# One common list of steps for five engines in a new order, in a two-layer graph attention kernel

**Profile.** How to read it: one execution, slowest core, us unless ns; L and a number is a source line. 1 busy time by engine, 2 the same in 40 slices (tenths; PEclk the granted TensorE clock), 3 DMA queues, 4 the chain that set the end, 5 groups by cost and what they waited for, 6 DMA issues and landing times.

```text
span 160.3 us, 2648 instructions; the slowest of 8 cores (159.2 to 160.3 us)
## 1 busy us (share of the span) xinstructions
PE 149.0 (93%) x932; PEld 92.5 (58%) x932; DVE 112.0 (70%) x238; ACT 95.5 (60%) x184; POOL 79.7 (50%) x87
## 2 busy tenths in 40 slices
PE   5999998999999889998799999999999999999870
PEld 1678877889787466576574355233323234859450
DVE  2146944698377999877769797868997341769873
ACT  3045538506845406069757797897997678967330
POOL 1000820923006804930019699979992370798930
PEclk9999999999999999999999999999999999999996
DMA  4799995000002841514306712660000000001032
GB/s 136 194 278 343 211 322 191 2 0 4 4 0 65 225 105 31 137 41 108 86 0 155 215 31 50 166 177 4 4 0 0 2 4 2 0 4 42 24 119 80
DMA packets 10045, 14.27 MB, mean 89 GB/s; under 512 B 2096, under 2 KB 6064, under 8 KB 10032
## 3 DMA queue, kind: packets, MB, share of 16 engines
q1 hardware_dynamic: 8496, 10.96, 24.0%
q0 software_dynamic: 1536, 3.15, 7.7%
HBM read 6.69 MB, written 1.05 MB: 48 GB/s over the span
## 4 chain that ended last, share of the span: by engine, by line
PE 78%; DVE 9%; ACT 8%; issue 2%; DVEq 0%; POOL 0%; POOLq 0%; ACTq 0%
PE scores L702 11%; PE misc L572 9%; PE misc L625 8%; PE denominators L737 7%; PE values L737 7%; PE misc L670 5%; PE misc L591 4%; PE misc L605 4%; PE scores L697 3%; PE misc L763 3%; PE scores L507 3%; PE values L728 2%; PE denominators L728 2%; PE misc L658 2%; ACT XNH L868 2%
## 5 line engine op out<-in xcount | busy, mean ns | idle before, releaser
L1083 DVE TENSOR_REDUCE mx<-misc 128x1 f32<-128x512 f32 x64 | 40.2, 681 | 4.7 <-PE misc L670 4.7
L436 POOL DMA_DIRECT2D KS<-K1H x32 | 16.1, 507 | 30.9 <-DVE K1L L1025 30.9
L1227 POOL TENSOR_TENSOR PR<-PR,ADJ 128x1024 f32<-128x1024 f32 x10 | 23.7, 2385 | 14.5 <-ACT PR L891 9.3
L891 ACT ACTIVATE PR<-scores 128x512 f32<-128x512 f32 x48 | 26.1, 596 | 8.0 <-PE scores L702 7.6
L702 PE MATMUL scores<-QS,KS 97*128 97x512 f32 x48 | 19.2, 463 | 0.0
L702 PEld LDWEIGHTS scores<-QS,KS 97*128 97x128 f32 x48 | 8.0, 187 | 15.6 <-ACT PR L891 7.8
L625 PE MATMUL misc<-U,P 128*128 128x257 f32 x64 | 15.2, 385 | 0.6 <-DVE X L1062 0.5
L670 PE MATMUL misc<-K1H,Q1H 32*128 32x512 f32 x64 | 13.1, 494 | 1.2 <-ACT ROWS L854 0.6
L914 ACT ACTIVATE scores<-ADJ 128x512 f32<-128x512 f32 x24 | 13.6, 612 | 0.0
L625 PEld LDWEIGHTS misc<-U,P 128*128 128x128 f32 x64 | 11.7, 189 | 3.1 <-issue 1.6
L1096 DVE TENSOR_TENSOR PR<-PR,ADJ 128x1024 f32<-128x1024 f32 x6 | 10.9, 1812 | 3.5 <-ACT PR L891 2.9
(11 more groups left out here) (172 smaller groups left out, 319.6 us busy)
## 6 DMA issues: line engine op xcount, KB each, us to landing
ADJ<-adj_t SPq DMA_DIRECT2D x2, 1024.0 KB, 12.3
KS<-K1H POOLq DMA_DIRECT2D x32, 64.0 KB, 2.3
QS<-Q1H SPq DMA_DIRECT2D x32, 64.0 KB, 2.2
P<-x_t SPq DMA_DIRECT2D x4, 256.0 KB, 7.7
X<-x SPq DMA_DIRECT2D x2, 512.0 KB, 13.9
KS<-K1L POOLq DMA_DIRECT2D x16, 64.0 KB, 2.3
QS<-Q1L SPq DMA_DIRECT2D x16, 64.0 KB, 2.4
out<-X SPq DMA_DIRECT2D x4, 256.0 KB, 2.4
```

The source lines that it names most:

```text
L436: queue.dma_start(stack[row:row + DK, PER_GROUP * group + h, :].bitcast(F32), src[part, group, :].bitcast(F32)).then_inc(loaded[g][group], ...
L891: act.activation(PR[quad % WEIGHT_BUFFERS][:, h, :], ST[n][:], ACT.Exp, scale=SCALE1).then_inc(exp_done, 1)
L1083: dve.tensor_reduce(mx1[g][:, group, h, t:t + 1], misc_bank(g, "max1", group, n)[:], AX.X, ALU.max, negate=True).then_inc(misc_drained["dv ...
L1227: pool.tensor_tensor(w, w, clipped, ALU.mult).then_inc(masked_pool, 1)
```

**Old kernel.**

| what | before |
|---|---|
| time, median of 3 (lowest to highest) | 162.68 us (162.26 to 162.91) |
| the profiled execution: its time, span of its slowest core | 162.06 us, 160.3 us |
| TensorE busy | 149.0 us (93%) |
| VectorE busy | 112.0 us (70%) |
| ScalarE busy | 95.5 us (60%) |
| GpSimd busy | 79.7 us (50%) |
| chain that ended last, by engine | PE 78%, DVE 9%, ACT 8% |

**Task.**

```python
# per graph: 512 nodes, 256 channels; adj is 512 x 512, mostly zeros
def layer0(x, adj):                      # one head of 256 channels
    q, k = x @ Wq + bq, x @ Wk + bk
    scores = where(adj == 0, -1e18, q @ k.T / sqrt(256))
    attn = where(adj == 0, 0.0, softmax(scores, axis=-1))
    return layer_norm(x + (attn @ x) @ Wc) * gamma + beta

def layer1(x, adj):                      # 8 heads of 32 channels
    q, k, v = heads(x @ Wq.T + bq), heads(x @ Wk.T + bk), heads(x @ Wv.T + bv)
    logits = q @ k.T / sqrt(32) + log(clip(adj, 1e-8))
    out = softmax(logits, axis=-1) @ v
    return layer_norm(x + out @ Wo.T + bo) * gamma + beta

out = layer1(layer0(x, adj), adj)
```

**Change tried.** Only `ORDER` changes; the steps are the same but for which masks VectorE does. VectorE has six `mask` steps in both lists: before three of graph 0 and three of graph 1, after one of graph 0 and five of graph 1; the rest go to GpSimd. Of the other moves these are the larger: the query bias products (`prepare`, `bias`) stand ahead of both halves of the first projection instead of between them; graph 1's `split` steps come later and apart; both `log` steps come earlier; graph 1's `clip` stands ahead of graph 0's `transpose` steps instead of behind them; graph 0's last `turn0` stands ahead of all of its `context0` steps; the first `seed1` stands ahead of `k1` 1; and `mrow1` of graph 0 ahead of graph 1's `stats0`.

```diff
-    (0, 'prepare', 'folded'), (0, 'split', 0), (0, 'split', 1), (0, 'q0', 0), (0, 'prepare', 'bias'), (0, 'q0', 1),
-    (0, 'u', 0), (0, 'bias'), (1, 'split', 0), (1, 'split', 1), (0, 'clip'), (0, 'u', 1), (0, 'u', 2), (0, 'u', 3),
...
-    (0, 'prepare', 'rows'), (0, 'context0', 0), (0, 'context0', 1), (1, 'bias'), (0, 'turn0', 3),
-    (0, 'context0', 2), (0, 'context0', 3), (0, 'stats0'), (1, 'q0', 0), (1, 'q0', 1), (0, 'norm0'), (1, 'u', 0),
-    (1, 'u', 1), (1, 'u', 2), (1, 'u', 3), (0, 'transpose', 0), (0, 'transpose', 1), (1, 'clip'), (1, 'floor'),
-    (1, 'score0', 0), (1, 'score0', 1), (0, 'ones_row'), (1, 'exp0', 0), (1, 'exp0', 1), (0, 'k1', 0), (0, 'q1', 0),
...
-    (1, 'context0', 0), (0, 'log'), (0, 'max1', 0, 5), (0, 'max1', 0, 6), (0, 'max1', 0, 7), (1, 'context0', 1),
-    (0, 'max1', 0, 8), (0, 'max1', 0, 9), (0, 'k1', 1), (1, 'turn0', 2), (1, 'turn0', 3), (0, 'max1', 0, 10),
-    (1, 'log'), (0, 'max1', 0, 11), (0, 'max1', 0, 12), (0, 'max1', 0, 13), (1, 'context0', 2), (0, 'max1', 0, 14),
-    (0, 'max1', 0, 15), (1, 'context0', 3), (1, 'stats0'), (0, 'mrow1', 0), (0, 'q1', 1), (0, 'seed1', 0, 0),
...
-    (1, 'residual'), (0, 'scores1', 3, 0), (0, 'mrow1', 1), (0, 'scores1', 3, 1), (0, 'mask', 2, 1),
...
-    (0, 'mask', 3, 0), (1, 'max1', 0, 12), (1, 'max1', 0, 13), (0, 'scores1', 4, 1), (0, 'values1', 1),
...
-    (0, 'denominators1', 5), (1, 'scores1', 0, 1), (0, 'mask', 7, 0), (0, 'values1', 5), (1, 'max1', 1, 12),
...
+    (0, 'prepare', 'folded'), (0, 'split', 0), (0, 'split', 1), (0, 'prepare', 'bias'), (0, 'q0', 0), (0, 'q0', 1),
+    (0, 'u', 0), (0, 'u', 1), (0, 'bias'), (0, 'u', 2), (0, 'clip'), (0, 'u', 3), (1, 'split', 0), (0, 'floor'),
+    (0, 'exp0', 0), (0, 'exp0', 1), (0, 'exp0', 2), (1, 'split', 1), (0, 'exp0', 3), (0, 'score0', 0),
...
+    (0, 'prepare', 'rows'), (0, 'turn0', 3), (0, 'context0', 0), (0, 'context0', 1), (0, 'context0', 2),
+    (0, 'context0', 3), (0, 'stats0'), (1, 'bias'), (0, 'log'), (1, 'q0', 0), (1, 'q0', 1), (0, 'norm0'),
+    (1, 'u', 0), (1, 'u', 1), (1, 'u', 2), (1, 'u', 3), (1, 'clip'), (0, 'transpose', 0), (0, 'transpose', 1),
+    (1, 'floor'), (1, 'exp0', 0), (1, 'exp0', 1), (1, 'score0', 0), (1, 'score0', 1), (1, 'log'), (0, 'k1', 0),
...
+    (0, 'max1', 0, 8), (0, 'max1', 0, 9), (0, 'seed1', 0, 0), (0, 'k1', 1), (1, 'turn0', 2), (1, 'turn0', 3),
...
+    (0, 'max1', 0, 14), (0, 'max1', 0, 15), (1, 'context0', 3), (0, 'mrow1', 0), (1, 'stats0'), (0, 'q1', 1),
...
+    (0, 'mrow1', 1), (0, 'scores1', 3, 1), (0, 'mask', 3, 1), (0, 'seed1', 4, 0), (1, 'q1', 1), (1, 'max1', 0, 8),
+    (1, 'max1', 0, 9), (1, 'max1', 0, 10), (0, 'denominators1', 1), (1, 'residual'), (0, 'scores1', 4, 0),
...
+    (1, 'mask', 3, 0), (0, 'high_output', 1), (1, 'denominators1', 0), (1, 'scores1', 2, 1), (1, 'values1', 0),
+    (1, 'scores1', 3, 0), (1, 'denominators1', 1), (1, 'mask', 3, 1), (1, 'scores1', 3, 1), (1, 'values1', 1),
...
+    (1, 'denominators1', 3), (1, 'scores1', 5, 0), (0, 'low_output', 1), (1, 'mask', 6, 0), (1, 'values1', 3),
...
```

More of the change, by code:

```diff
@@ L35 @@
 ORDER = [
-    (0, 'prepare', 'folded'), (0, 'split', 0), (0, 'split', 1), (0, 'q0', 0), (0, 'prepare', 'bias'), (0, 'q0', 1),
[5 rows of a table removed]
-    (1, 'u', 1), (1, 'u', 2), (1, 'u', 3), (0, 'transpose', 0), (0, 'transpose', 1), (1, 'clip'), (1, 'floor'),
[36 rows of a table removed]
-    (0, 'project', 2), (1, 'high_output', 0), (0, 'project', 3), (0, 'stats1', 1), (0, 'stats1', 2),
[3 rows of a table removed]
[L83 to L90, removed]
+    (0, 'prepare', 'folded'), (0, 'split', 0), (0, 'split', 1), (0, 'prepare', 'bias'), (0, 'q0', 0), (0, 'q0', 1),
[35 rows of a table added]
+    (0, 'inverse', 1), (1, 'scores1', 2, 0), (0, 'normalise', 1), (1, 'mrow1', 1), (1, 'mask', 2, 0),
[4 rows of a table added]
+    (1, 'normalise', 0), (1, 'scores1', 6, 0), (0, 'project', 0), (0, 'stats1', 0), (0, 'project', 1),
+    (1, 'inverse', 0), (1, 'scores1', 7, 0), (0, 'stats1', 1), (0, 'project', 2), (0, 'project', 3),
[5 rows of a table added]
+    (1, 'low', 0), (1, 'low', 1), (1, 'scores1', 10, 0), (1, 'ahead', 1), (1, 'project', 0), (1, 'project', 1),
+    (1, 'stats1', 0), (1, 'scores1', 11, 0), (1, 'centre', 0), (1, 'values1', 8), (1, 'values1', 9),
+    (1, 'denominators1', 9), (1, 'denominators1', 10), (1, 'mask', 11, 0), (1, 'stats1', 1), (1, 'centre', 1),
+    (1, 'inverse', 2), (1, 'values1', 10), (1, 'finish', 0), (1, 'part', 2), (1, 'part', 3), (1, 'low', 2),
+    (1, 'values1', 11), (1, 'denominators1', 11), (1, 'low', 3), (1, 'finish', 1), (1, 'stats1', 2),
+    (1, 'stats1', 3), (1, 'ahead', 2), (0, 'output', 1), (1, 'ahead', 3), (1, 'centre', 2), (1, 'centre', 3),
+    (1, 'finish', 2), (1, 'finish', 3), (1, 'project', 2), (1, 'project', 3),
 ]
```

**Outcome.** Run time went up by 4.2%.

The kernel became slower: 169.69 us, median of 4 runs (169.09 to 169.96), beside 162.80 us; the ratio is 1.0422, 95% interval 1.0382 to 1.0463. The profiled execution took 169.87 us, its slowest core 168.1 us.

What follows compares the result with a forecast made beforehand. The prediction took TensorE to bound the kernel, with only its gaps to win back. Its terms, 0.6 + 0.5 - 0.3 = 0.8 us faster, gave 161.9 us, with a range of 160.3 to 164.0 us.

Steps and rivals of the forecast that it cites:

- TensorE bounds the kernel, so only its gaps can be won back: TensorE, full from 80 us on: only gaps winnable, 0.58 us between 50 and 55 us, 1.46 us between 70 and 80.
- Graph 1's clip ahead of the two subtractions gives 0.6 us: VectorE's 1.22 us clip falls into 2.06 us of waiting; maxima start about 1 us earlier, TensorE gets 0.6 us.
- The earlier seed and maxima row give 0.5 us out of the gap of 70 to 80 us: TensorE's gap of 70 to 80 us: first scores and ScalarE's work behind them come some 0.5 us earlier.
- Graph 0's last turn ahead of all contexts costs 0.3 us: Graph 0's last turn, with a split in front of its exponential, costs perhaps 0.3 us.
- Graph 0's masks, 3.6 us off VectorE and 4.8 us onto GpSimd, count as nothing: Two masks fewer on VectorE, 3.6 us, but 4.8 us more on GpSimd, equally full there: counted as nothing.
- It ends slower if GpSimd's added work delays the last masks and with them the denominators: GpSimd's 4.8 us delays graph 0's last masks some 2 us beyond 0.8 won: about 163.9 us; slower by over 0.5%, chance 0.26.

**Why the prediction was wrong.**

The prediction was 161.9 us, 0.8 us faster; the kernel took 169.69 us, 4.2% more. The main cause: one mask of VectorE, an operation of 1.23 us, took 6.50 us, because GpSimd ran three masks and a multiplication without letting it in; the low part of graph 1's queries, next in VectorE's queue, came late, TensorE waited 4.52 us for it and then ran at half clock until about 110 us, which cost 3.8 us more. With only a wait put between GpSimd's masks, in the same order, the kernel took 0.9970 of the time before (0.9951 to 0.9990).

Step by step:
- *TensorE bounds the kernel, so only its gaps can be won back.* Right for gains. It left out that a new gap can open where TensorE was full: the loss lies between 97 and 111 us, where it had been busy 9.98 and 9.99 of 10 us.
- *Graph 1's clip ahead of the two subtractions gives 0.6 us.* The clip moved into idle time and the row maxima began at 44.14 instead of 45.29 us. But the change also puts 1.14 us of logarithms at 46.54 us into ScalarE's queue ahead of the key rows, which were written from 47.58 us instead of 47.69 us. 0.1 us was left of it.
- *The earlier seed and maxima row give 0.5 us out of the gap of 70 to 80 us.* That gap shrank by 0.9 us, and the lead over the kernel before was 0.4 us at the first scores of quad 1 (84.43 against 84.85 us), the 0.1 us of the clip included.
- *Graph 0's last turn ahead of all contexts costs 0.3 us.* It cost nothing: graph 1's projection begins at 34.18 us in both traces.
- *Graph 0's masks, 3.6 us off VectorE and 4.8 us onto GpSimd, count as nothing.* This step failed: the wait of one engine for the other was put at nothing, and it measured 6.50 - 1.23 = 5.3 us on one mask. The two sums were treated as work on two separate engines, each operation at its mean, in a stretch (110 to 120 us) that holds only one of the three masks in question; the other two ran at 94.35 and 101.30 us. And VectorE's masks were not of one length even before: six of them took 1.22 to 3.10 us, and the two longest overlapped GpSimd's operations and ended about 1.1 us after one of them did (VectorE and GpSimd, before):
```profile
94.35 2.11 DVE L1096 TENSOR_TENSOR PR<-PR,ADJ 128x1024 f32<-128x1024 f32 x1
115.70 3.10 DVE L1096 TENSOR_TENSOR PR<-PR,ADJ 128x1024 f32<-128x1024 f32 x1
```
```profile
92.99 2.39 POOL L1214 TENSOR_TENSOR xn<-xn,spread 128x1024 f32<-128x1024 f32 x1
115.31 2.40 POOL L1214 TENSOR_TENSOR xn<-xn,spread 128x1024 f32<-128x1024 f32 x1
```
The mean of 1.81 us hid that they had been waiting.
- *It ends slower if GpSimd's added work delays the last masks and with them the denominators.* The direction was right and the route was not. With all of graph 0's masks on GpSimd, 2.4 us more than in the change, the ratio was 1.0131, not more than in the change. In the changed kernel TensorE waited not for a mask of GpSimd but for VectorE's operation behind VectorE's own mask.

The forecast of 0.8 us came out as a sum for the other moves: with the masks of quads 2 and 3 and the residual back in their places, the ratio was 0.9954 (0.9931 to 0.9976), 0.75 us faster. Its terms did not: 0.4 us in all at quad 1 and nothing lost, where 0.6 + 0.5 - 0.3 was forecast, and where the rest came from was not traced. That the sum fits is in part luck.

Two moves of the change make the loss together. In the order before, with only the masks and the residual moved, so that GpSimd has three masks in a row, the kernel took 162.82 us (ratio 1.0024); with graph 1's key projection also moved later, so that GpSimd's key transfers run straight into the row, it took 170.96 us. In the changed order, that projection moved earlier brought the mask to 1.75 us.

The Trainium skill's page "SBUF — State Buffer", section "SBUF: two separate sides", bears on it: an operation of VectorE with two SBUF inputs and one of GpSimd that reads SBUF need the same pair of ports, which is an exclusive lock, and whoever starts first has it for the whole instruction while the other is fully blocked. The traces agree that the two take turns: VectorE's mask ended 1.1 us after a GpSimd operation did, and the GpSimd operation behind it came out longer by 0.8 to 1.0 us. Read as a lock that goes to the waiting engine after one instruction, the mask waiting from 94.30 us would have begun when GpSimd's second mask ended, at about 95.05 us, as it did where the same three masks ran in the order before; in the changed kernel it was passed over there and again at 97.4 us. The measurement decides: VectorE can wait for longer than one instruction of GpSimd.

**What to carry to other kernels.**

Where VectorE and GpSimd both run elementwise operations on two SBUF tensors at the same time, take the spread of each operation's duration, not its mean: one that ends a fixed time after the other engine's operation was waiting for it. Count a row of GpSimd operations as one block for VectorE unless the trace shows otherwise. For that time, keep such operations with something urgent behind them off VectorE. Where they can't be kept off, let each GpSimd operation wait for the end of the one before it: here that cost 0.17 us a mask and gave back the whole loss. A wait of TensorE can be paid a second time in its clock: here 3.8 us on top of 4.52 us.

**What the runs showed of the hardware.**

Who gets in between two GpSimd operations that do not wait for each other went with what GpSimd did ahead of the row. Each line is the slowest core of its trace; the other cores were within 0.1 us of it in what VectorE's operation took:

| ahead of GpSimd's row | VectorE's operation, alone | took |
|---|---|---|
| key transfers, no idle (changed order) | mask, 1.23 us | 6.50 us |
| the same, a wait of the third mask met later | mask, 1.23 us | 6.51 us |
| key transfers, no idle (order before, keys later) | mask, 1.23 us | 7.15 us |
| key transfers, no idle (all of graph 0's masks on GpSimd) | output correction, 0.68 us | 5.63 us |
| key transfers, no idle (order before, masks of quads 2 and 3; its second row) | mask, 1.23 us | 4.16 us |
| key transfers, no idle (changed order, keys earlier; its second row) | output correction, 0.68 us | 4.14 us |
| 1.33 us idle (order before, masks of quads 2 and 3) | mask, 1.23 us | 1.78 us |
| 1.26 us idle, then a memset of 0.20 us (the same) | mask, 1.23 us | 1.89 us |
| 1.07 us idle (changed order, first mask waits) | mask, 1.23 us | 2.93 us |
| 3.9 us idle (changed order, keys earlier) | mask, 1.23 us | 1.75 us |

GpSimd's masks begin 2.32 to 2.36 us apart in both kinds of row as long as VectorE is not let in, so the row itself does not show which kind it is.

Three cases do not fit. In the changed kernel, in the one whose third mask waits longer and in the one with quads 2 and 3 undone, one core's output correction took 3.04, 3.03 and 3.00 us although GpSimd had stood idle 3.88, 3.89 and 1.20 us ahead of its row. In each it came only 0.06 to 0.09 us before GpSimd's next operation began; on other cores it came as close and got in.

Why it goes with the idle time stays open. Every row without any came right behind GpSimd's own key transfers, so the two are not told apart; that the memset right ahead of the row did no harm leaves the transfers as a rival.

TensorE's granted clock fell after the long waits: on the slowest core it was 0.50 of full speed (1.2 GHz) between 100 and 110 us after the wait of 4.5 us, and 0.52 after that of 5.2 us. After waits of 0.5 and 1.0 us, with a wait between GpSimd's masks or ahead of the first, it stayed at 1.00. But the length of the wait alone does not decide. After the wait of 1.80 us, with all of graph 0's masks on GpSimd, the clock between 120 and 130 us was 0.83 on three cores and 1.00 on five. With the key projection earlier it was 0.83 between 80 and 90 us on seven cores and 1.00 on one, all of them busy 9.45 to 9.56 of those 10 us; on the slowest core TensorE's longest wait from 70 to 90 us was 0.24 us.
